# Weight sums and plain blocks stored by SyncE's queue, between the loads of raw weights

## What was changed

The five stores of a chunk leave GpSimd's program and go to SyncE's, where they stand between the loads of the raw quarters: the plain blocks of chunk c behind the load of quarter 1 of chunk c+1, the first 10 sums behind that of quarter 2, the other 10 behind that of quarter 3. The waits for VectorE's sums are the same, and stand in SyncE's program now; the plain blocks wait once, for all four casts of their chunk.

```diff
--- before.py
+++ after.py
@@ -773,8 +773,42 @@
                 if i == 5:
                     load_raw(0)
                     load_raw(1)
+
+
+            def to_mix(c, s0, n):
+                cl = c % 16
+                og, kh = cl // 2, cl % 2
+                o = (og * KC + 4 * kh) * 128
+                return hmix[c // 16][s0:s0 + n, :, o:o + 512].rearrange("s p x -> p s x")
+
+            def store_plain(c):
+                ch = CHUNK[c % 2][:].rearrange("p (q b) c m -> p q b (c m)", q=4)
+                sync.wait_ge(a_cast, 4 * c + 4)
+                for q in range(2):
+                    sync.dma_start(out=to_mix(c, N_MADE + 2 * q, 2), in_=ch[:, q, 0:2]).then_inc(d_plain[c % 2], 16)
+                sync.dma_start(out=to_mix(c, N_MADE + 4, 2), in_=ch[:, 2:4, 0]).then_inc(d_plain[c % 2], 16)
+
+            def store_first(c):
+                sync.wait_ge(v_mix, N_SUMS * c + SUMS_A)
+                sync.dma_start(out=to_mix(c, 0, 10), in_=MADE[:, 0:10]).then_inc(d_madea, 16)
+
+            def store_others(c):
+                sync.wait_ge(v_mix, N_SUMS * (c + 1))
+                sync.dma_start(out=to_mix(c, 10, N_MADE - 10), in_=MADE[:, 10:N_MADE]).then_inc(d_madeb, 16)
+
+
             for n in range(2, 128):
                 load_raw(n)
+                c = n // 4
+                if n % 4 == 1:
+                    store_plain(c - 1)
+                elif n % 4 == 2 and c > 0:
+                    store_first(c - 1)
+                elif n % 4 == 3 and c > 0:
+                    store_others(c - 1)
+            store_plain(31)
+            store_first(31)
+            store_others(31)
 
             def load_gate_slab(g):
 
@@ -992,25 +1026,6 @@
                 if 2 * oq + 1 < len(x_sums):
                     x_add(2 * oq + 1)
                 x_store(2 * oq)
-
-
-            def to_mix(c, s0, n):
-                cl = c % 16
-                og, kh = cl // 2, cl % 2
-                o = (og * KC + 4 * kh) * 128
-                return hmix[c // 16][s0:s0 + n, :, o:o + 512].rearrange("s p x -> p s x")
-
-            for c in range(32):
-                ch = CHUNK[c % 2][:].rearrange("p (q b) c m -> p q b (c m)", q=4)
-                gpsimd.wait_ge(a_cast, 4 * c + 2)
-                for q in range(2):
-                    gpsimd.dma_start(out=to_mix(c, N_MADE + 2 * q, 2), in_=ch[:, q, 0:2]).then_inc(d_plain[c % 2], 16)
-                gpsimd.wait_ge(a_cast, 4 * c + 4)
-                gpsimd.dma_start(out=to_mix(c, N_MADE + 4, 2), in_=ch[:, 2:4, 0]).then_inc(d_plain[c % 2], 16)
-                gpsimd.wait_ge(v_mix, N_SUMS * c + SUMS_A)
-                gpsimd.dma_start(out=to_mix(c, 0, 10), in_=MADE[:, 0:10]).then_inc(d_madea, 16)
-                gpsimd.wait_ge(v_mix, N_SUMS * (c + 1))
-                gpsimd.dma_start(out=to_mix(c, 10, N_MADE - 10), in_=MADE[:, 10:N_MADE]).then_inc(d_madeb, 16)
 
 
             gpsimd.wait_ge(d_madea, 16 * 32)
```

## The computation

```python
xn = _layernorm(x, axis=-1)
x = x + _L0_attn_ref(xn, Wq, Wk, Wv) + _L0_ffn_ref(xn, ...)

def _L0_ffn_ref(x, w1_w, w1_s, w2_w, w2_s, h1_w, h1_s, h2_w, h2_s, w3_w, w3_s):
    def _tlin(x, w, s):
        return jnp.einsum('bsi,oi->bso', x, w) * s
    h = jax.nn.silu(_tlin(x, w1_w, w1_s)) * _tlin(x, w2_w, w2_s)
    h = jax.nn.gelu(_tlin(h, h1_w, h1_s), approximate=False)   # h1_w: 4096 x 4096
    h = jax.nn.gelu(_tlin(h, h2_w, h2_s), approximate=False)   # h2_w: 4096 x 4096
    return _tlin(h, w3_w, w3_s)
```

## Baseline

| what | value |
|---|---|
| time, median of 3 runs | 5150.81 us |
| the two lower runs | 5147.59 and 5150.81 us |
| time of the profiled execution | 5146.65 us |
| span of its slowest core | 5145.1 us |
| TensorE busy | 5059.7 us (98%) |
| VectorE busy | 2941.6 us (57%) |
| ScalarE busy | 1092.7 us (21%) |
| GpSimd busy | 1354.5 us (26%) |
| SyncE's DMA queue (hardware_dynamic) | 703.19 MB |
| GpSimd's DMA queue (software_dynamic) | 163.07 MB |

### Profiler output for the unedited kernel

How to read it: one execution, slowest core, us unless ns; L and a number is a source line. 1 busy time by engine, 2 the same in 40 slices (tenths; PEclk the granted TensorE clock), 3 DMA queues, 4 the chain that set the end, 5 groups by cost and what they waited for, 6 DMA issues and landing times.

```text
span 5145.1 us, 96837 instructions; the slowest of 8 cores (5127.0 to 5145.1 us)
## 1 busy us (share of the span) xinstructions
PE 5059.7 (98%) x40032; PEld 3926.7 (76%) x40032; DVE 2941.6 (57%) x3320; ACT 1092.7 (21%) x1336; POOL 1354.5 (26%) x508
## 2 busy tenths in 40 slices
PE   8899999999999999999999999999999999999999
PEld 3588884444444458678888888888888888888888
DVE  6454547844445456337556576565565765656753
ACT  3222211232332321101221121112211211122121
POOL 0111104511111110116436300264263002633630
PEclk9999999999999999999999999999999999999999
DMA  5971116688888884244444544544445445444444
GB/s 148 144 120 44 41 48 215 231 286 272 281 276 272 281 269 155 104 144 155 148 154 151 171 162 157 179 149 151 153 149 173 160 161 176 149 156 148 153 151 148
DMA packets 217058, 872.44 MB, mean 170 GB/s; under 512 B 15920, under 2 KB 99888, under 8 KB 142640
## 3 DMA queue, kind: packets, MB, share of 16 engines
q1 hardware_dynamic: 179072, 703.19, 41.0%
q0 software_dynamic: 37552, 163.07, 12.5%
HBM read 728.31 MB, written 188.22 MB: 178 GB/s over the span
## 4 chain that ended last, share of the span: by engine, by line
PE 84%; DMA 8%; DVE 4%; issue 2%; ACT 1%; POOL 1%; DVEq 0%; SPq 0%; ACTq 0%; POOLq 0%
PE ps L1835 49%; PE ps L1817 11%; PE ps L1681 9%; PE ps L1771 8%; DMA HRAW<-h1c 4%; PE ps L1747 2%; PE ps L1792 2%; PE ps L1695 2%; DVE MADE L1284 1%; DMA HRAW<-h2c 1%; ACT CHUNK L1543 1%; DMA w1b<-w1c 1%; DMA XT<-x_ds 1%; DMA hmix<-MADE 1%; DMA y<-STG 1%
## 5 line engine op out<-in xcount | busy, mean ns | idle before, releaser
L1835 PE MATMUL ps<-HL,SLAB 128*128 128x256 bf16 x23040 | 2521.1, 273 | 12.0 <-DVE STG L1369 12.0
L1835 PEld LDWEIGHTS ps<-HL,SLAB 128*128 128x128 bf16 x23040 | 2256.9, 98 | 275.9 <-issue 12.5
L1316 DVE TENSOR_TENSOR REG<-REG,ps 128x1024 f32<-128x1024 f32 x816 | 956.5, 1214 | 720.9 <-PE ps L1835 656.8
L1035 POOL TENSOR_TENSOR TMP<-REG 128x2048 f32<-128x2048 f32 x126 | 580.4, 4608 | 2035.7 <-DVE HL L1304 1182.0
L1817 PE MATMUL ps<-XG,SLABG 128*128 128x256 bf16 x5376 | 587.4, 273 | 0.0
L1817 PEld LDWEIGHTS ps<-XG,SLABG 128*128 128x128 bf16 x5376 | 526.0, 98 | 61.1
L1601 ACT CAST HL<-TMP 128x2048 bf16<-128x2048 f32 x126 | 239.0, 1897 | 1403.4 <-PE ps L1835 1124.0
L1771 PE MATMUL ps<-ACTH,CHUNK 128*128 128x512 bf16 x2048 | 526.4, 379 | 7.9 <-DVE ACTL L1250 6.1
L1771 PE MATMUL ps<-ACTL,CHUNK 128*128 128x512 bf16 x2048 | 526.2, 379 | 0.0
L1304 DVE TENSOR_TENSOR HL<-TMP,HL 128x2048 bf16<-128x2048 f32 x126 | 364.2, 2891 | 227.1 <-ACT HL L1601 227.1
L1035 POOL TENSOR_TENSOR TMP<-TMP,REG 128x2048 f32<-128x2048 f32 x90 | 447.0, 4967 | 13.2 <-POOL TMP L1035 0.4
(11 more groups left out here) (151 smaller groups left out, 3526.4 us busy)
## 6 DMA issues: line engine op xcount, KB each, us to landing
SLAB<-hmix SPq DMA_DIRECT2D x312, 1024.0 KB, 5.0
hmix<-MADE POOLq DMA_DIRECT2D x64, 1280.0 KB, 13.1
HRAW<-h1c SPq DMA_DIRECT2D x64, 1024.0 KB, 9.2
HRAW<-h2c SPq DMA_DIRECT2D x64, 1024.0 KB, 9.2
SLABG<-gmix SPq DMA_DIRECT2D x60, 1024.0 KB, 5.0
SLAB<-w3b SPq DMA_DIRECT2D x56, 1024.0 KB, 4.9
hmix<-CHUNK POOLq DMA_DIRECT2D x96, 256.0 KB, 12.9
gmix<-GMADE POOLq DMA_DIRECT2D x8, 2560.0 KB, 14.1
```

What stands on the lines that cost most here:

```text
L1035: gpsimd.tensor_tensor(TMP[m % 2][:], a, REG[st.src][:, b], ALU.add if sg > 0 else ALU.subtract,).then_inc(g_sum, 1)
L1316: vector.tensor_tensor(blk, blk, part, ALU.add if sg > 0 else ALU.subtract).then_inc(v_out, 1)
L1835: mm = tensor.matmul(dst, SLAB[buf][:, o, kc, :], HL[st.use % 3][:, k, kc], start=(k == 0 and kc == 0), stop=(k == 1 and kc == KC - 1))
```

## A guess before measuring

TensorE bounds the stage, DMA engines next; the change makes a chain of about 59.5 us less overlap against 54.8. Losing 4 to 5 us for each of 16 pairs, less about 15 slack, adds some 55: 5200 us, range 5146 to 5285.

## On the chip

The kernel now needs 2.7% more time.

The changed kernel takes 5283.33 to 5293.39 us where the kernel before takes 5147.59 to 5150.81 us. The ratio is 1.0267, with a 95% interval of 1.0243 to 1.0291: it is slower by about 137 us. Single executions of either kernel are disturbed and take longer (up to 6103.63 us before, 5526.76 us after), and no ratio here counts them.

What follows compares the result with a forecast made beforehand.

Steps and rivals of the forecast that it cites:

- GpSimd's 26.61 us of idle time before one store of sums: Before an even chunk's first store of sums: GpSimd waited 26.61 us for VectorE; SyncE would now stand there, ahead of a load.
- the length of the cycle of two chunks: In the chunk stage: one chain of about 59.5 us less some overlap, against 54.8 us of TensorE work.
- 9 us from the start of the GELU to the store: At the cycle's end: 9 us to the first store of an even chunk's sums, VectorE's sums beginning behind the GELU.
- 47 us of transfers as one unbroken block: Loads and stores of two chunks: 47 us on the DMA engines, at 23.5 us a chunk.
- 2 us of landing: After a cycle's transfers: an estimated 2 us until the last one lands, ahead of the 1.9 us cast.
- 15 us of slack in the two chunk buffers: Across the 16 pairs of chunks: the two chunk buffers hold about 15 us of slack, taken off the total loss.
- The transfers in one queue: Stores of 1 KB pieces might run slower from SyncE's queue: two more microseconds a chunk would give over 5260 us.
- The strongest way to the other side: Loads land early enough that casts keep their lead and TensorE never waits: 5149 us; no separate chance given.
- The stages behind: After the stage of the chunks: they stay as they are.

Runs made afterwards that it cites:

- the same late waits without the stores: Against the kernel before, SyncE got only the waits for sums, with three loads sent ahead of the even chunks' waits; stores stayed with GpSimd; ratio 1.0009.
- with the stores among them: Against the changed kernel, even chunks' stores of sums moved behind the load of quarter 1 two chunks on, all stores on SyncE's queue; 5200.5 us.
- all sums stored late: Against the changed kernel, every chunk's two stores of sums moved behind the load of quarter 1 two chunks on, in SyncE's queue; ratio 1.0133.

## Review

### Why the prediction was wrong

The direction, the kind of cause and the stage that it strikes (the 32 chunks of weights) were right; the size was not, and one link of the chain was the wrong one. 5200 us with a range up to 5285 was forecast, 5292.1 us was measured (5283.33 to 5293.39 us in the executions that the ratio counts), and the loss was 137 us in place of some 55.

**The main cause of the measured slowdown** is that SyncE, which loads the raw weights, now waits for VectorE's sums in front of its next loads. With those two waits alone added to SyncE's program, and every store left with GpSimd, the kernel took 5270.59 to 5304.65 us, a ratio of 1.0244 (1.0199 to 1.0288) against 1.0267 (1.0243 to 1.0291) for the whole change. Moving only the plain blocks' stores, which add no such wait, gave 0.9994 (0.9981 to 1.0007). The forecast rested on GpSimd's 26.61 us of idle time before one store of sums, and read it rightly: it did no harm in GpSimd's program, where only stores stood behind it, and did in SyncE's, where loads do. The Trainium skill, "DMA: Bandwidth & Descriptors", section "Anatomy of one DMA — SWDGE (gpsimd) path", says that DMA engines never wait on a semaphore, the issuing sequencer does so before it sends the DMA. The trace agrees, with a DMA share of 0.00 for 11 us while SyncE stood in the wait.

**The step that failed is the length of the cycle of two chunks**, the time from one even chunk's sums to the next even chunk's. It was forecast as about 59.5 us less some overlap, and measured as 65.2 us in one cycle and 64.1 us in the mean.

- The forecast took the wait for the first 16 sums, ahead of the load of an odd chunk's last quarter, as the link of the chain, 9 us from the start of the GELU to the store. In the trace the chain runs through the wait for all 30 sums, ahead of the load of the next even chunk's first quarter, and from the start of the GELU to that load it is 15.1 us (1354.10 to 1369.21). These 6 us are the miss in the cycle. With the last quarter's load put ahead of the first wait the kernel still took 1.0213 (1.0188 to 1.0238) of the time before: freeing that load gave back a fifth.
- The rest of the cycle came out right by luck. The forecast had 50.9 us for it: 47 us of transfers as one unbroken block, 2 us of landing and a cast of 1.9. Measured, from that load to the next GELU, are 50.1 us (1369.21 to 1419.34), but of another make: with two raw buffers each load behind the first waits for a cast, so the chain is load, cast, load, cast, with four loads of 6.70 to 15.82 us from issue to landing, 41.4 us together, and a cast behind each.
- The sum itself was off too: its terms as written add up to 60.6 us, and its 9 us already begin with the GELU, which is counted once more as 0.7 us.
- No row stands behind the 15 us of slack in the two chunk buffers, which the forecast took off the loss. The stretch of the casts, from the start of the first to that of the last, grew by 144.1 us (875.0 to 1019.1), and TensorE's last matmul started 38.3 us after that cast before and 31.0 after, so the slack took up about 7 us. A pair of chunks lost 8.6 us in the mean (138 us of the stage over 16 pairs), where the forecast had 4 to 5, and 3.4 once the slack was taken off.

**The transfers in one queue** were named only as a way to be worse: two more microseconds a chunk, if stores in pieces of 1 KB run slower from SyncE's queue. The DMA engines did need more time for the same bytes, about 1.3 us a chunk (809 us busy in the stage in place of 766), but they stood idle in the waits, and the whole change (1.0267) can't be told from the waits alone (1.0244). That does not show that the stores' move added nothing to it, as the kernel with the waits alone also lost time in a way that the changed kernel does not: VectorE waited 227.4 us there for its stores to land, 1.6 us in the changed kernel. The stores' move shows once the waits are out of the way: the same late waits without the stores gave 1.0009; with the stores among them the kernel took 5200.5 us, in one execution, beside 5154.91 to 5167.78 us for the kernel before; and with all sums stored late it was 1.0133 (1.0103 to 1.0162). What it is in the move, the shared queue, the smaller pieces or the time to send them, stays open.

**The strongest way to the other side**, that loads alone in one queue with the stores would land early enough for the casts to keep their lead, did not come: ScalarE's wait for raw weights went from 310.3 to 630.4 us.

**The clock** was not in the forecast. TensorE's matmuls in the stage took 917.8 us after and 885.2 before, 32.6 us more, with a mean granted clock of 0.95 after and 1.00 before. A part of them ran at the lower of its two levels, 1.2 GHz in place of 2.4, behind the waits for casts: from 1375.00 to 1380.00 us, behind one such wait, the granted clock was 0.66.

```profile
1375.00:1380.00 5.00, 4.64 (x14) 1.80 (x15) 3.68 (x10) 0.21 (x1) 0.00 (x0) 0.66 1.07 327
```

Together with 106.7 us of waiting the 32.6 us make 139.3 us, about the stage's growth. But TensorE's matmuls are only 1.5% of the chain that sets the stage's length (43.5% before), so the slower matmuls fill time that it would otherwise have waited. By this trace they are no second cause; no run kept the clock up to test it.

**The stages behind** stayed nearly as they were, as forecast: 3240 us before and 3249 after.

### What to carry to other kernels

Before a DMA moves from one engine's program to another's, look at the idle time in front of it in the trace and at what ended it: that wait moves along, and everything behind it in the new program pays for it. If it has to move, put as many loads ahead of it as the buffers allow; three loads ahead of the even chunks' waits made 346.4 us of waiting free here, while one load gave back only a fifth of the loss. And where loads with two buffers feed a chain, try bursts of large stores from another engine's queue: with all sums' stores late in the loads' queue the kernel took 1.0133 of the time before, with late waits alone and the stores in GpSimd's queue 1.0009.

### What the runs showed of the hardware

Sending a DMA is not always quick. In the kernel that put both stores of sums and the three plain stores of a chunk in one burst into SyncE's queue, one store of 256 KB took 8.945 us to be sent, where the median of the same line is 1.193 us in that kernel and 0.457 us in the changed one; SyncE sends nothing else in that time. What it waits for, the traces don't tell.

How much of ScalarE's waiting reaches TensorE differs much: in the kernel before, ScalarE waited 310.3 us for raw weights and TensorE 1.8 us for ScalarE; after the change it was 630.4 us and 106.7 us.
